# Layer tile: attention output produced already turned, probabilities divided on VectorE behind the rotations

**Trace summary.** The page is one execution under the profiler, slowest core; times in us unless marked ns, Lnnn a source line. Parts: engine busy times, 40 slices in busy tenths (PEclk is TensorE's granted clock), DMA queues, the critical chain, the costliest instruction groups (busy, mean ns, idle before and its releaser), DMA issues. The chain is left out here.

```text
span 4690.7 us, 193250 instructions
## 1 busy us (share of the span) xinstructions
PE 4021.4 (86%) x73396; PEld 3322.6 (71%) x73409; DVE 3493.0 (74%) x6502; ACT 3349.1 (71%) x6191; POOL 2759.2 (59%) x3196
## 2 busy tenths in 40 slices
PE   6888854755656699999999999999999999999997
PEld 3444421544344588888888888878888888888886
DVE  5666445222524789999999999999999999999994
ACT  5676411332333489989998999989998999889995
POOL 3333233333123667767777777767776777777772
PEclk8898876777877799999999999999999999999999
DMA  3000040432121211122111211122111211121111
GB/s 154 1 0 0 0 138 28 146 101 74 55 93 32 60 45 47 45 58 53 48 48 41 69 44 49 44 62 52 42 49 56 54 49 44 42 70 46 47 45 38
DMA packets 141809, 254.39 MB, mean 54 GB/s; under 512 B 34032, under 2 KB 57072, under 8 KB 137072
## 3 DMA queue, kind: packets, MB, share of 16 engines
q1 hardware_dynamic: 133520, 235.31, 17.4%
q0 software_dynamic: 8192, 17.84, 1.2%
HBM read 70.58 MB, written 44.04 MB: 24 GB/s over the span
## 5 line engine op out<-in xcount | busy, mean ns | idle before, releaser
L2651 POOL TENSOR_TENSOR d_rc<-d_rc,d_rs 128x512 f32<-128x512 f32 x768 | 967.7, 1281 | 315.6 <-DVE d_rs L2735 277.7
L2661 POOL TENSOR_TENSOR d_rc<-d_rc,d_inv 128x1024 f32<-128x1024 f32 x384 | 723.1, 1903 | 132.7 <-DVE d_inv L2756 132.5
L2468 ACT ACTIVATE d_sq<-d_pair 128x512 f32<-128x512 f32 x768 | 454.6, 592 | 238.4 <-DVE d_rs L2735 140.2
L2221 PE MATMUL d_pair<-d_W_high,d_xs_high 128*128 128x512 f32 x1152 | 523.9, 455 | 96.9 <-issue 42.0
L2735 DVE TENSOR_TENSOR d_rc<-d_pair,d_rot 128x512 f32<-128x512 f32 x768 | 524.4, 683 | 15.6 <-ACT d_sq L2468 9.8
L2735 DVE TENSOR_TENSOR d_rs<-d_pair,d_rot 128x512 f32<-128x512 f32 x768 | 522.3, 680 | 0.0
L2221 PE MATMUL d_pair<-d_W_low,d_xs_high 128*128 128x512 f32 x1152 | 462.1, 401 | 0.0
L2221 PE MATMUL d_pair<-d_W_high,d_xs_low 128*128 128x512 f32 x1152 | 460.7, 400 | 1.3 <-issue 1.3
L2745 DVE TENSOR_REDUCE d_ss<-d_sq 128x16 f32<-128x1024 f32 x384 | 448.2, 1208 | 0.0
L2763 DVE TENSOR_REDUCE d_mx<-d_pair 128x16 f32<-128x1024 f32 x192 | 234.9, 1224 | 215.8 <-PE d_pair L2307 215.8
L2368 PEld LDWEIGHTS d_pair<-d_OT,d_Wo 128*128 128x128 f32 x3072 | 373.6, 192 | 18.1 <-issue 1.5
(11 more groups left out here) (382 smaller groups left out, 10457.6 us busy)
## 6 DMA issues: line engine op xcount, KB each, us to landing
d_VW<-d_V SPq DMA_DIRECT2D x768, 128.0 KB, 2.4
d_VW<-d_V SPq DMA_DIRECT2D x576, 64.0 KB, 2.0
leaf_rows<-a_zeros SPq DMA_DIRECT2D x12, 1152.0 KB, 14.6
q_xrow<-leaf_rows SPq DMA_DIRECT2D x24, 576.0 KB
leaf_out<-q_yrow SPq DMA_DIRECT2D x24, 512.0 KB, 2.6
d_W_whole<-Wqkv_dram SPq DMA_DIRECT2D x7, 1536.0 KB, 6.4
f_xrow<-leaf_rows SPq DMA_DIRECT2D x8, 576.0 KB, 4.0
b_table<-q_w_dram SPq DMA_DIRECT2D x4, 1024.0 KB, 8.3
```

The lines of the kernel that those rows point to most:

```text
L2221: mm = nc.tensor.matmul(target, x_part[:, t.par, :], w_part[:, c, :], start=n == 0, stop=n == 2)
L2468: nc.scalar.activation(sq[:, half, 512 * j:512 * j + 512], ps[:, j, :], ACT.Square).then_inc(s[f"s{qk}{j}_ready"], 1)
L2651: nc.gpsimd.tensor_tensor(own[:, :, a, :], own[:, :, a, :], other[:, :, 1 - a, :], ALU.add).then_inc(s[f"add{qk}_ready"], 1)
L2661: nc.gpsimd.tensor_tensor(heads(rc[:, t.par, half, :]), heads(rc[:, t.par, half, :]), inv[:, t.par, half, :].unsqueeze(2).to_broadcast([12 ...
```

**Starting point.**

- Time, median of three runs (lowest to highest): 4691.46 us (4690.82 to 4692.65)
- The profiled execution's own time; its span: 4692.48 us; 4690.7 us
- Busy share of the span: PE, DVE, ACT, POOL: 86%, 74%, 71%, 59%
- Busy in 2000 to 4600 us: PE, DVE, ACT, POOL: 2518.45, 2361.03, 2312.74, 1940.14 us
- DVE's row maxima wait for PE's scores, 2000 to 4600 us: 178.9 us, 161 times
- ACT's copy to `OT` waits for PE's turns, 2000 to 4600 us: 72.8 us, 161 times
- Eight turns of `On` on PE, one tile: 1.04 us
- Reciprocal of the sums (`rden`) on DVE, one: 253 ns

**Reference program.**

```python
for i in range(DEPTH):                      # 6
    x = attn_layer(shift_tokens(x), Wqkv[i], q_scale[i], k_scale[i], Wo[i]) + x
    x = ffn_layer(shift_tokens(x), ln_g[i], ln_b[i], W1[i], b1[i], W2[i], b2[i]) + x

def attn_layer(x, Wqkv, qs, ksc, Wo):
    q, k, v = jnp.split(x @ Wqkv, 3, -1)    # 16 heads of 64
    q, k = l2norm(q) * qs, l2norm(k) * ksc  # then rotary, with scales
    ...
    out = local_attention(q, k, v)          # windows of 32, each sees the one before
    return out.transpose(0, 2, 1, 3).reshape(b, n, INNER) @ Wo

def local_attention(q, k, v):
    ...
    sim = jnp.einsum('bhwie,bhwje->bhwij', bq, bk2) * QK_SCALE
    attn = jax.nn.softmax(jnp.where(mask, -big, sim), -1)
    return jnp.einsum('bhwij,bhwje->bhwie', attn, bv2)

def ffn_layer(x, g, bln, W1, b1, W2, b2):
    xn = layer_norm(x) * g + bln
    a, gate = jnp.split(xn @ W1 + b1, 2, -1)
    return a * gelu(gate) @ W2 + b2
```

**Change tried.** TensorE's attention swaps the roles of its operands: the values are now the stationary side (64 rows by 64 columns) and the turned probabilities the moving one (32 columns), so that the output comes out with the head's entries on partitions and needs no turn. Blocks of odd windows put the two heads of a pair into the other's place, by a swap in the scores and in the copies of the values. The division by the sums is now made on the probabilities before they are turned, and sums, reciprocal and division stand at the end of VectorE's slot. ScalarE copies the attention output from PSUM to `OT` behind the exponentials. All stages behind the attention move one slot ahead.

```diff
 # TensorE
-    s_pair[WIN * w:WIN * w + WIN, odd, hp * DH:hp * DH + DH],
+    s_pair[WIN * w:WIN * w + WIN, odd ^ (w & 1), hp * DH:hp * DH + DH],
...
 def probabilities_turned(t):
-    wait(pe, "p_ready", t)
+    wait(pe, "pn_ready", t)
...
 def attend(t):
     for hp in range(HP):
-        for odd in range(2):
-            rows = slice(64 * odd, 64 * odd + 64)
-            for w in range(4):
-                mm = nc.tensor.matmul(
-                    o_pair[WIN * w:WIN * w + WIN, odd, hp * DH:hp * DH + DH],
-                    PT[rows, hp, WIN * w:WIN * w + WIN],
-                    window_values(t, w, odd)[:, hp * DH:hp * DH + DH], start=True, stop=True)
+        for w in range(4):
+            for half in range(2):
+                rows = slice(64 * half, 64 * half + 64)
+                odd = half ^ (w & 1)
+                at = DH * hp + WIN * (w // 2)
+                mm = nc.tensor.matmul(o_pair[64 * odd:64 * odd + 64, w & 1, at:at + WIN], window_values(t, w, half)[:, hp * DH:hp * DH + DH],
+                                      PT[rows, hp, WIN * w:WIN * w + WIN], start=True, stop=True)
...
-    turn(ot_pair, lambda hp: On[:, hp, :, :].rearrange("p a d -> p (a d)"), "ot_done")
...
 # ScalarE
 def take_attention_turned(t):
-    wait(act, "ot_done", t)
+    wait(act, "pv_done", t)
...
 def slot(tile):
-    gate(tile(7))
+    gate(tile(6))
     load_exp(tile(3))
     take_values(tile(2), 0)
     squares(tile(1), 0, "q", 1)
     exponentials(tile(3))
-    squares_centred(tile(6))
-    load_sqrt(tile(6))
-    deviation(tile(6))
+    take_attention_turned(tile(4))
+    squares_centred(tile(5))
+    load_sqrt(tile(5))
+    deviation(tile(5))
     squares(tile(1), 1, "k", 1)
     take_values(tile(2), 1)
     squares(tile(1), 0, "q", 0)
     squares(tile(1), 1, "k", 0)
-    normalised(tile(6))
+    normalised(tile(5))
     take_queries_turned(tile(2))
     take_keys_turned(tile(2))
-    take_attention_turned(tile(4))
     take_probabilities_turned(tile(3))
     lengths(tile(1))
...
 # VectorE
-def normalised_attention(t):
+def normalised(t):
     wait(dve, "rden_ready", t)
-    nc.vector.tensor_tensor(On[:].rearrange("p h a d -> p a h d"), o_pair[:].rearrange("p a (h d) -> p a h d", d=DH),
-                            rden[:].rearrange("p (h a) -> p a h", a=2).unsqueeze(3).to_broadcast([128, 2, HP, DH]),
-                            ALU.mult).then_inc(s["on_ready"], 1)
+    probabilities = P[:].rearrange("p h a d -> p (h a) d")
+    nc.vector.tensor_tensor(probabilities, probabilities, rden[:].unsqueeze(2).to_broadcast([128, HEADS, DH]), ALU.mult)\
+        .then_inc(s["pn_ready"], 1)
...
 def slot(tile):
-    add_attention(tile(5))
+    add_attention(tile(4))
     rotated(tile(1), 1, "k", 1)
     squared_lengths(tile(1), 1, "k")
     squared_lengths(tile(1), 0, "q")
-    gated(tile(7))
+    gated(tile(6))
     split_weights(tile(1), ("v1",))
-    denominators(tile(3))
     row_maxima(tile(2))
     inverse_lengths(tile(1))
     centred_scores(tile(2))
-    normalised_attention(tile(3))
     split_weights(tile(0), ("q1", "k0", "q0", "k1"))
     tables(tile(0))
     rotated(tile(0), 0, "q", 1)
-    add_feed_forward(tile(7))
+    add_feed_forward(tile(6))
     rotated(tile(0), 0, "q", 0)
-    layernorm(tile(5))
+    layernorm(tile(4))
     split_weights(tile(0), ("v0",))
     rotated(tile(0), 1, "k", 0)
+    denominators(tile(2))
+    normalised(tile(2))
```

More of the change, by code:

```diff
@@ L1986, in local_attention_layers @@
         VW = sb("d_VW", [128, 2, 4, HEAD_COLS])
-        On = sb("d_On", [128, HP, 2, DH])
-        OT = sb("d_OT", [128, HP, 128])
+        OT = sb("d_OT", [128, 2, HP, DH])
         xs2 = sb("d_xs2", [128, 128])
@@ L1998, in local_attention_layers @@
         pair = [ctx.enter_context(nc.psum_tensor(f"d_pair{i}", [128, 2, 512], F32)) for i in range(4)]
-        k_pair, q_pair, v_pair, kt_pair, qt_pair, s_pair, pt_pair, o_pair, ot_pair = (pair[i] for i in (3, 2, 2, 2, 0, 1, 0, 0, 1))
+        k_pair, q_pair, v_pair, kt_pair, qt_pair, s_pair, pt_pair, o_pair = (pair[i] for i in (3, 2, 2, 2, 0, 1, 0, 0))
         proj_bank, down_bank, centred_bank = pair[1][:, 0, :], pair[1][:, 0, :], pair[1][:, 1, :]
@@ L2007, in local_attention_layers @@
             tq_done tk_done qt_ready kt_ready s_done mx_ready sc_ready p_ready den_ready rden_ready pt_done pt_ready
-            v0_ready v1_ready vw_in0 vw_in1 pv_done on_ready ot_done ot_ready proj_done xm_ready xs2_ready
+            v0_ready v1_ready vw_in0 vw_in1 pn_ready pv_done ot_ready proj_done xm_ready xs2_ready
             mean_done xsq_ready std_ready rstd_ready xh_ready xht_done xn_ready upa_done upg_done g_ready h_ready down_done x_ready
@@ L2162, in spread @@
                     sp.dma_start(VW[at:at + 64, t.par, 2, :], V[32:96, t.par, odd, :]).then_inc(done, 16)
-                sp.dma_start(VW[64:128, t.par, 1, :], V[0:64, t.par, 1, :]).then_inc(done, 16)
-                sp.dma_start(VW[0:64, t.par, 3, :], V[64:128, t.par, 0, :]).then_inc(done, 16)
+                sp.dma_start(VW[64:128, t.par, 1, :], V[0:64, t.par, 0, :]).then_inc(done, 16)
+                sp.dma_start(VW[0:64, t.par, 3, :], V[64:128, t.par, 1, :]).then_inc(done, 16)
             def slot(tile):
@@ L2174, in slot @@
                     load_projections(t.l + 1)
-                t = tile(4)
+                t = tile(3)
                 if t.live and t.first:
@@ L2179, in slot @@
                     sp.dma_start(Wo[:], of_layer("Wo", t.l).rearrange("o (h p) n -> p (o h) n", p=128)).then_inc(s["wo_in"], 16)
-                t = tile(5)
+                t = tile(4)
                 if t.live and t.first:
@@ L2187, in slot @@
                     sp.dma_start(W1g[:], of_layer("W1", t.l)[:, :, HID:].rearrange("o p n -> p (o n)")).then_inc(s["w1g_in"], 16)
-                t = tile(6)
+                t = tile(5)
                 if t.live and t.first:
@@ L2227, in queries @@
                 if j == 1:
-                    wait(pe, "g_ready", t, -6, HCH)
+                    wait(pe, "g_ready", t, -5, HCH)
                     if t.edge:
@@ L2240, in keys @@
                 if j == 0:
-                    wait(pe, "h_ready", t, -7, HCH)
+                    wait(pe, "h_ready", t, -6, HCH)
                     if t.edge:
@@ L2257, in values @@
                     if t.edge:
-                        wait(pe, "g_ready", t, -5, HCH)
+                        wait(pe, "g_ready", t, -4, HCH)
                         wait(pe, "kt_ready", t, -1)
@@ L2271, in queries_turned @@
                 wait(pe, "finq_ready", t)
-                wait(pe, "on_ready", t, -2)
+                wait(pe, "ot_ready", t, -2)
                 if t.edge:
@@ L2293, in scores @@
                 wait(pe, "qt_ready", t)
-                wait(pe, "ot_ready", t, -2)
+                wait(pe, "xm_ready", t, -2)
+                wait(pe, "xn_ready", t, -3)
                 if t.edge:
@@ L2316, in probabilities_turned, with window_values @@
                     return
-                wait(pe, "p_ready", t)
+                wait(pe, "pn_ready", t)
                 wait(pe, "qt_ready", t, 1)
                 if t.edge:
-                    wait(pe, "on_ready", t, -1)
+                    wait(pe, "ot_ready", t, -1)
                 turn(pt_pair, lambda hp: P[:, hp, :, :].rearrange("p a d -> p (a d)"), "pt_done")
[L2323 to L2327, removed]
+            def window_values(t, w, half):
+                rows = slice(64 * half, 64 * half + 64)
+                if (w, half) in ((1, 0), (3, 1)):
+                    return V[rows, t.par, 1 - half, :]
+                return VW[rows, t.par, w, :]
             def attend(t):
@@ L2336, in attend @@
                 for hp in range(HP):
-                    for odd in range(2):
-                        rows = slice(64 * odd, 64 * odd + 64)
-                        for w in range(4):
-                            mm = nc.tensor.matmul(
-                                o_pair[WIN * w:WIN * w + WIN, odd, hp * DH:hp * DH + DH],
-                                PT[rows, hp, WIN * w:WIN * w + WIN],
-                                window_values(t, w, odd)[:, hp * DH:hp * DH + DH], start=True, stop=True)
-                mm.then_inc(s["pv_done"], 1)
[L2346 to L2354, removed]
-                turn(ot_pair, lambda hp: On[:, hp, :, :].rearrange("p a d -> p (a d)"), "ot_done")
+                    for w in range(4):
+                        for half in range(2):
+                            rows = slice(64 * half, 64 * half + 64)
+                            odd = half ^ (w & 1)
+                            at = DH * hp + WIN * (w // 2)
+                            mm = nc.tensor.matmul(o_pair[64 * odd:64 * odd + 64, w & 1, at:at + WIN], window_values(t, w, half)[:, hp * DH:hp * DH + DH],
+                                                  PT[rows, hp, WIN * w:WIN * w + WIN], start=True, stop=True)
+                mm.then_inc(s["pv_done"], 1)
             def project(t):
@@ L2364, in project @@
```

(49 more changed lines are left out.)

**Estimate beforehand.** Bound by chains through in-order queues: a slot of 15.59 + 2.67 - 1.17 + 1.03, less some 0.5, is 17.6 us; 385 us more over 192 slots, less 16 us for the pipeline, gives 5,060 us (4,960 to 5,110).

**Outcome.** Run time went up by 6.5%.

The changed kernel takes 4996.15 us (median of eight runs, 4988.52 to 5000.69) beside 4691.76 us for the kernel before: 304 us more, a ratio of 1.0647 with a 95% interval of 1.0636 to 1.0659. The profiled execution took 4999.3 us, with a span of 4997.4 us.

The account below looks back on a forecast made before the run.

Parts of the forecast that it names:

- The main cause: End of VectorE's slot: sums, reciprocal and division, 2.67 us, delay the squared lengths ScalarE's root needs, closing a one-slot loop.
- The copy to OT: ScalarE between root and deviation: 1.03 us now inside that stretch, added to the slot.
- 2.0 us more per slot: Whole loop: a slot grows from 15.59 to 17.6 us, 385 us over 192 slots.
- The allowance of 0.5 us: Taken off the slot's sum for a short wait inside the root-to-deviation stretch and overlaps of neighbours: some 0.5 us.
- The slack of 1.17 us: Between VectorE's squared lengths and ScalarE's root: 1.17 us to spare before, not covering the 2.67 us moved there.
- The 16 us for the shorter pipeline: Whole kernel: the pipeline is one slot shorter, which gives back 16 us.
- The step that missed: TensorE's attention: eight output turns go, 1.04 us of a slot, so its work shrinks but can't help.
- The rival: TensorE's queue alone paces the slot: saved turns gain 200 us, ending at 4,490 us; chance of faster 0.09.

**Why the prediction was right, and where its terms were off.**

**The outcome.** The prediction was 5,060 us, 4,960 to 5,110, slower. Measured were 4996.15 us, 304 us more than before.

**The main cause.** It said that the sums, their reciprocal and the division, put at the end of VectorE's slot, stand ahead of the squared lengths that ScalarE's square root waits for, and that this closes a loop through the two in-order queues. That is what the runs show. In the changed kernel the root waits 1.5 us in each slot for the squared lengths, which it did not do before. With nothing reading the quotient, the kernel took 4983.27 us with sums and division at the end of the slot, and 4765.9 us with the sums, and a multiplication of the same size for the division, where they stood before: 217 of the 304 us hang on the place.

**The copy to OT.** It said that this copy, moved between the root and the deviation, lengthens the loop. With the copy alone put behind the deviation the kernel took 4892.77 us, 103 us less. The two shares overlap, since the loop passes through both: 217 and 103 come to more than 304, and they are not to be added.

**The size.** It forecast 2.0 us more per slot; measured were 1.68 in the slot read from the timelines and 1.64 on average. Sums, reciprocal and division were counted as 2.67 us and took 2.68, from the start of the sums to the start of XM, the instruction behind them. Their stretch, from the second half of the last rotation to the end of the squared lengths, grew by only 2.35, since an idle 0.2 us on VectorE ahead of XM, with the overlap of neighbours that it had broken, went away. The copy to OT was counted as 1.03 us, and its stretch grew by 0.53: it adds 0.84 from start to start, and a wait of 0.32 us for TensorE, which the kernel before has in about half of its slots, was gone from the same stretch. The allowance of 0.5 us for all this was 0.35 too small. The slack of 1.17 us ahead of the root was used up, but for 0.09. The 16 us for the shorter pipeline did not show: from the last root to the end of the span the kernel took 94.0 us before and 88.6 after.

**The step that missed.** The prediction took TensorE's work to shrink by the eight turns, 1.04 us a slot, and priced the new attention at nothing. The new pass costs more. Groups of the kernel before and then of the kernel after, 2100 to 4600 us (count | busy us, mean ns; the first of each is most of the attention's multiplications, the second their loads of the stationary side):

```profile
L2340 PE MATMUL d_pair<-d_VW,d_PT 64*32 64x64 f32 x15168 | 230.3, 225 | 0.0
...
L2340 PEld LDWEIGHTS d_pair<-d_VW,d_PT 64*32 64x32 f32 x15168 | 209.3, 105 | 6.9
```

```profile
L2343 PE MATMUL d_pair<-d_PT,d_VW 64*64 64x32 f32 x13617 | 292.6, 220 | 0.0
...
L2343 PEld LDWEIGHTS d_pair<-d_PT,d_VW 64*64 64x64 f32 x13612 | 276.8, 135 | 13.0
```

A tile has 96 of these, so the new group is busy 2.06 us per tile; the old form, with 32 stationary columns instead of 64, took 1.46 us (230.3 us over 158 tiles). A multiplication with half as many moving columns took 220 ns where it had taken 225, the load of the wider stationary side 135 ns where it had taken 105, and the pass as a whole 0.6 us more, over half of the 1.04 us that the turns had taken. TensorE's busy time in all did not shrink by the 200 us of the turns: it was 4021.4 us before and 4091.3 after (it varies in the profiles, from 4009.2 to 4122.7 us in kernels with the whole new attention). The 220 ns beside the 225 agree with the Trainium skill, TensorEngine Tiling (Array Packing), section Instruction Overhead: a matmul has a fixed cost that makes it pointless to cut a dimension that is already small. The miss did little harm to the forecast, which had TensorE off the loop, and that held: with half of the attention multiplications left out the kernel still took 4975.05 us.

**The rival.** The way to a faster kernel was that TensorE's queue alone paces the slot and its saved turns come through. It failed: the kernel became slower, and taking half of the attention multiplications, some 1 us a slot, off TensorE brought only 21 us.

**What stays open.** With VectorE's order of before, and for the division a stand-in that reads one input from SBUF and collides with nothing, the kernel took 4754.14 us, 64 us over the kernel before. Its trace shows ScalarE waiting 0.5 us a slot for the new attention and copying OT, both ahead of the deviation, for which VectorE then waits 0.8 us a slot. That the rest lies there is not shown by a run, and the two were not told apart.

**What to carry to other kernels.**

In a loop of slots on several in-order queues, write down the closed chain through the queues, with starts and ends from a timeline, before moving an instruction: here it cost its time, less the slack, in the loop that it was put on, though VectorE was busy for only 71% of the span and even where nobody read the quotient. Ask of each new place what stands right behind it on the same queue and who waits for that; putting sums and division ahead of the layernorm instead only moved the delay from ScalarE's root to TensorE's turn, and the kernel took 5044.68 us. Price the new form of a multiplication by itself, not only the turn that it saves.

**What the runs showed that was not expected.**

A multiplication on VectorE of 128 by 1024 fp32, both inputs in SBUF, took 1225 ns on average as the division at the end of the slot, where GpSimd was idle (in the slot looked at, from 3012.76 to 3016.10, with the division from 3013.23 to 3014.46). Back in VectorE's order of before, where it fell together with GpSimd's multiplication of the same size, it took 2181 ns, and GpSimd's went from 1914 to 2394 ns. A sum over the same elements at the same place, with one input in SBUF, took 1220 ns, and GpSimd's multiplication 1904. One slot of the kernel with the two inputs shows the order, first VectorE's timeline and then GpSimd's.

```profile
3007.68 2.40 DVE L2779 TENSOR_TENSOR d_Pn<-d_sc,d_rden 128x1024 f32<-128x1024 f32 x1
```

```profile
3007.10 4.75 POOL L2649 TENSOR_TENSOR d_rc<-d_rc,d_inv 128x1024 f32<-128x1024 f32 x2
```

GpSimd began first; 1.90 us later, at about 3009.0, the first of its two multiplications would end (an estimate from the 1904 ns above), and VectorE's own 1.2 us from there end at 3010.2, close to the 3010.08 of the row. This agrees with the Trainium skill, SBUF — State Buffer, section Who interferes with whom: a VectorE instruction with two inputs in SBUF and a GpSimd instruction that reads SBUF take turns, and the later one is blocked. Yet freeing these 0.96 us a slot on VectorE gave some 12 us (4765.9 to 4754.14 us, within the scatter of the runs): VectorE then waited 0.8 us a slot for ScalarE's deviation instead.
